# Rotary products added in SBUF before the transpose, in an attention and FFN kernel on eight cores

### Which function is being tuned?

```python
q = _layernorm(q, qn_g, qn_b)
k = _layernorm(k, kn_g, kn_b)
cos, sin = _rope_tables(s, D, ROPE_BASE)
q = q * cos + _rotate_half(q) * sin
k = k * cos + _rotate_half(k) * sin
...
scores = jnp.einsum('bhqd,bhkd->bhqk', q, k) / jnp.sqrt(jnp.float32(D))
```

### Which lines change?

A new stage `rotate` adds `m2` to `m1` in SBUF, and the transposes for that part then take `tabC` and the sum alone. All 24 parts get a `rotate`, 15 on VectorE and 9 on GpSimd. A second new stage, `biased`, is written but stands in no list, so it never runs. `second` waits for the `rotate` of the turn before it in place of its transposes. The four lists are rewritten. In them GpSimd has 11 `first` (4 before), 9 `second` (7), 4 `wglo` (1) and 10 `hlo` (5), with 2 `fwlo` as before. The `warm` matmuls on an idle tile are as many as before, in other places. The lists are left out here, but for GpSimd's up to its last turn.

```diff
@@ GPSIMD_ORDER
-    lnroot.0 wglo.0.1 lnroot.1 power.0.0 power.0.1 first.0.0 power.0.2 second.0.1 power.1.0 second.0.2 power.1.1
-    power.1.2 second.1.0 power.2.0 power.2.1 fwlo.3 first.2.1 power.2.2 power.3.0 power.3.1 first.3.1 power.3.2
-    second.3.1 power.4.0 power.4.1 first.4.1 power.4.2 power.5.0 power.5.1 second.5.1 power.5.2 power.6.0
-    power.6.1 power.6.2 power.7.0 power.7.1 second.7.0 power.7.2 second.7.1 fwlo.5 froot.0 froot.1 hlo.0.4
...
+    lnroot.0 wglo.0.1 lnroot.1 power.0.0 power.0.1 first.0.0 first.0.1 power.0.2 power.1.0 power.1.1 power.1.2
+    first.1.1 second.1.1 power.2.0 power.2.1 second.2.0 wglo.2.0 power.2.2 second.2.1 first.2.1 power.3.0
+    power.3.1 rotate.2.2 second.3.1 power.3.2 first.3.0 first.3.1 power.4.0 rotate.3.0 rotate.3.2 power.4.1
+    wglo.3.0 wglo.3.1 first.4.0 power.4.2 rotate.4.0 power.5.0 first.4.1 rotate.4.2 power.5.1 power.5.2 fwlo.0
+    second.5.1 power.6.0 power.6.1 first.6.1 second.6.0 power.6.2 fwlo.2 rotate.6.0 power.7.0 power.7.1
+    second.6.2 rotate.6.2 first.7.1 power.7.2 second.7.1 first.7.2 second.7.2 rotate.7.1 rotate.7.2 froot.0
...
@@ rope_ready
-        def rope_ready(eng, t, u):
+        def rope_ready(eng, t, u, sums=False):
             eng.wait_ge(qn_ready, U * t + u + 1)
-            after(eng, turned["turnq"], U * (t - 1) + u + 1)
             if t == 0:
                 eng.wait_ge(*split("tables", u // 2))
+            elif sums and (t - 1, u) in ROTATED:
+                eng.wait_ge(*split("rotate", t - 1, u))
+            else:
+                eng.wait_ge(turned["turnq"], U * (t - 1) + u + 1)
...
         def second(eng, t, u):
-            rope_ready(eng, t, u)
+            rope_ready(eng, t, u, True)
...
+        def rotate(eng, t, u):
+            eng.wait_ge(*split("first", t, u))
+            eng.wait_ge(*split("biased" if (t, u) in BIASED else "second", t, u))
+            n = QC if u < 2 else NB * D
+            eng.tensor_tensor(m1[:, u, 0:n], m1[:, u, 0:n], m2[:, u, 0:n], ALU.add).then_inc(split("rotate", t, u)[0], 1)
...
                 def turn_qk(t, u):
-                    pe.wait_ge(*split("first", t, u))
                     bank = take_turn_bank(("turnq", t, u))
                     heads = range(REP if u < 2 else NB)
-                    for h in heads:
-                        turn_onto(bank[:, h * P:(h + 1) * P], tabC[:, 0, u, :] if u < 2 else tabC[:, 1, h, :], h == 0)
-                    for h in heads:
-                        turn_onto(bank[:, h * P:(h + 1) * P], m1[:, u, h * D:(h + 1) * D], False)
-                    pe.wait_ge(*split("second", t, u))
-                    for h in heads:
-                        mm = turn_onto(bank[:, h * P:(h + 1) * P], m2[:, u, h * D:(h + 1) * D], False)
+                    sources = [(m1, u, "rotate" if (t, u) in ROTATED else "first")]
+                    if (t, u) not in ROTATED:
+                        sources.append((m2, u, "biased" if (t, u) in BIASED else "second"))
+                    clear = True
+                    if (t, u) not in BIASED:
+                        if t == 0:
+                            pe.wait_ge(*split("tables", u // 2))
+                        for h in heads:
+                            mm = turn_onto(bank[:, h * P:(h + 1) * P], tabC[:, 0, u, :] if u < 2 else tabC[:, 1, h, :], h == 0)
+                        clear = False
+                    for m, row, kind in sources:
+                        pe.wait_ge(*split(kind, t, u))
+                        for h in heads:
+                            mm = turn_onto(bank[:, h * P:(h + 1) * P], m[:, row, h * D:(h + 1) * D], clear and h == 0)
+                        clear = False
                     mm.then_inc(turned["turnq"], 1)
```

More of the change, by code:

```diff
@@ L51 @@
 SHARED = ("wglo", "wolo", "fwlo", "rwlo", "mixlo", "orest", "klo", "hlo", "diff", "xyadd", "wgsum", "tables", "first",
-          "second")
+          "second", "biased", "rotate")
 STEPS = {"tables": 5}
@@ L95 @@
 TENSOR_ORDER = stages_of("""
[L96 to L115, removed]
@@ L116 @@
-    down.3.7
+    warm.11 turnx.0 warm.11 project.0.0 project.0.1 warm.7 turnx.1 project.0.2 project.1.0 warm.9 warm.2
+    turnq.0.0 warm.2 turnq.0.1 project.1.1 project.1.2 turnq.0.2 warm.5 warm.2 scores.0.0 scores.0.1 project.2.0
+    project.2.1 scores.0.2 turnp.0.0 turnq.1.0 turnq.1.1 turnq.1.2 project.2.2 sums.0.0 project.3.0 scores.1.0
+    turnp.0.1 turnp.0.2 scores.1.1 project.3.1 scores.1.2 turnq.2.0 turnq.2.1 project.3.2 sums.0.1 turnq.2.2
+    project.4.0 turnp.1.0 scores.2.0 scores.2.1 turnp.1.1 turnp.1.2 out.0 project.4.1 scores.2.2 turnq.3.0
@@ new lines @@
+    turnq.3.1 turnq.3.2 project.4.2 sums.1.0 turnp.2.0 sums.1.1 scores.3.0 turnp.2.1 scores.3.1 project.5.0
+    turnp.2.2 turnq.4.0 out.1 scores.3.2 turnq.4.1 sums.2.0 project.5.1 project.5.2 turnq.4.2 sums.2.1
+    scores.4.0 scores.4.1 turnp.3.0 project.6.0 turnp.3.1 turnp.3.2 sums.3.0 out.2 scores.4.2 project.6.1
+    turnq.5.0 project.6.2 turnq.5.1 turnq.5.2 sums.3.1 turnp.4.0 scores.5.0 turnp.4.1 turnp.4.2 project.7.0
+    sums.4.0 out.3 scores.5.1 project.7.1 scores.5.2 sums.4.1 turnq.6.0 project.7.2 turnq.6.1 turnp.5.0
@@ new lines @@
+    turnq.6.2 out.4 turnp.5.1 turnp.5.2 sums.5.0 scores.6.0 scores.6.1 sums.5.1 turnq.7.0 scores.6.2 turnq.7.1
+    turnq.7.2 out.5 turnp.6.0 turnp.6.1 scores.7.0 turnp.6.2 scores.7.1 fturn.0 sums.6.0 sums.6.1 up.0.0
+    scores.7.2 up.0.1 out.6 turnp.7.0 turnp.7.1 turnp.7.2 up.0.2 up.0.3 down.0.0 sums.7.0 down.0.1 sums.7.1
+    up.0.4 down.0.2 out.7 up.0.5 up.0.6 down.0.3 down.0.4 fturn.1 up.0.7 down.0.5 up.1.0 up.1.1 down.0.6
+    down.0.7 up.1.2 down.1.0 up.1.3 down.1.1 up.1.4 rturn.0.0 down.1.2 up.1.5 down.1.3 up.1.6 down.1.4 up.1.7
@@ new lines @@
+    down.1.5 proj.0.0 down.1.6 down.1.7 proj.0.1 proj.0.2 rturn.1.0 warm.4.1 warm.8.1 rout.0 proj.1.0 warm.4.1
+    rturn.0.1 proj.1.1 proj.1.2 key.0.0 key.0.1 key.0.2 rout.1 key.0.3 cr.0 val.0.0 rturn.1.1 val.0.1 val.0.2
+    val.0.3 key.1.0 key.1.1 key.1.2 cr.1 fturn.2 key.1.3 val.1.0 up.2.0 up.2.1 up.2.2 val.1.1 up.2.3 down.2.0
+    down.2.1 up.2.4 val.1.2 val.1.3 down.2.2 up.2.5 down.2.3 up.2.6 down.2.4 fturn.3 up.2.7 down.2.5 down.2.6
+    up.3.0 up.3.1 up.3.2 down.2.7 up.3.3 down.3.0 down.3.1 up.3.4 down.3.2 up.3.5 up.3.6 down.3.3 up.3.7
@@ L117 @@
+    down.3.4 down.3.5 down.3.6 down.3.7
 """)
 SCALAR_ORDER = stages_of("""
[L119 to L142, removed]
+    wgsum.0.1 wghi.0.0 xhi.0 wghi.0.1 wghi.1.0 square.0.0 wohi.0 square.0.1 normalise.0.0 xhi.1 normalise.0.1
@@ new lines @@
+    wohi.1 square.0.2 wghi.1.1 vhi.0 square.1.0 fwhi.0 fwhi.1 normalise.0.2 normalise.1.0 fwhi.2 qhi.0.0
+    square.1.1 qhi.0.1 square.1.2 qhi.0.2 vhi.1 fwhi.3 normalise.1.1 wghi.2.0 normalise.1.2 exps.0.0 square.2.0
+    exps.0.1 square.2.1 phi.0.0 normalise.2.0 qhi.1.0 qhi.1.1 normalise.2.1 qhi.1.2 exps.0.2 square.2.2 ohi.0.0
+    vhi.2 fwhi.4 square.3.0 normalise.2.2 phi.0.1 exps.1.0 wghi.2.1 square.3.1 normalise.3.0 phi.0.2 qhi.2.0
+    qhi.2.1 normalise.3.1 square.3.2 exps.1.1 vhi.3 qhi.2.2 ohi.0.1 exps.1.2 phi.1.0 normalise.3.2 square.4.0
@@ new lines @@
+    exps.2.0 phi.1.1 wghi.3.0 phi.1.2 normalise.4.0 square.4.1 exps.2.1 qhi.3.0 exps.2.2 qhi.3.1 qhi.3.2
+    wghi.3.1 ohi.1.0 normalise.4.1 square.4.2 phi.2.0 ohi.1.1 vhi.4 square.5.0 phi.2.1 exps.3.0 phi.2.2 exps.3.1
+    normalise.4.2 qhi.4.0 normalise.5.0 exps.3.2 ohi.2.0 qhi.4.1 square.5.1 qhi.4.2 wohi.2 square.5.2 ohi.2.1
+    vhi.5 normalise.5.1 phi.3.0 normalise.5.2 square.6.0 phi.3.1 phi.3.2 exps.4.0 ohi.3.0 normalise.6.0
+    square.6.1 qhi.5.0 exps.4.1 exps.4.2 qhi.5.1 square.6.2 qhi.5.2 normalise.6.1 ohi.3.1 vhi.6 phi.4.0
@@ new lines @@
+    square.7.0 phi.4.1 phi.4.2 exps.5.0 normalise.6.2 ohi.4.0 exps.5.1 square.7.1 normalise.7.0 wohi.3 ohi.4.1
+    qhi.6.0 exps.5.2 square.7.2 qhi.6.1 qhi.6.2 normalise.7.1 phi.5.0 vhi.7 phi.5.1 phi.5.2 ohi.5.0
+    normalise.7.2 exps.6.0 ohi.5.1 exps.6.1 qhi.7.0 qhi.7.1 qhi.7.2 exps.6.2 phi.6.0 fwhi.5 phi.6.1 phi.6.2
+    rwhi.0 fxhi.0 ohi.6.0 exps.7.0 ohi.6.1 exps.7.1 exps.7.2 silu.0.0 silu.0.1 hhi.0.0 rwhi.1 phi.7.0 phi.7.1
+    silu.0.2 phi.7.2 hhi.0.1 rwhi.2 silu.0.3 rwhi.3 ohi.7.0 hhi.0.2 ohi.7.1 hhi.0.3 silu.0.4 silu.0.5 hhi.0.4
@@ new lines @@
+    rwhi.4 hhi.0.5 silu.0.6 fxhi.1 silu.0.7 rwhi.5 hhi.0.6 hhi.0.7 silu.1.0 silu.1.1 hhi.1.0 rwhi.6 silu.1.2
+    hhi.1.1 hhi.1.2 silu.1.3 silu.1.4 hhi.1.3 rshift.0.0 silu.1.5 hhi.1.4 mixhi.0.0 hhi.1.5 silu.1.6 hhi.1.6
+    mixhi.0.1 silu.1.7 hhi.1.7 mixhi.0.2 wexp.0 rtanh.0 rshift.1.0 ohat.0 mixhi.1.0 mixhi.1.1 mixhi.1.2
+    rshift.0.1 wexp.1 mixhi.0.3 rtanh.1 ksilu.0.0 khi.0.0 ohat.1 ksilu.0.1 mixhi.0.4 khi.0.1 ksilu.0.2 khi.0.2
+    ksilu.0.3 khi.0.3 rshift.1.1 ctanh.0 mixhi.1.3 mixhi.1.4 ksilu.1.0 khi.1.0 ksilu.1.1 fxhi.2 ksilu.1.2
@@ L143 @@
+    khi.1.1 silu.2.0 hhi.2.0 ctanh.1 silu.2.1 silu.2.2 hhi.2.1 khi.1.2 hhi.2.2 silu.2.3 ksilu.1.3 khi.1.3
+    hhi.2.3 silu.2.4 hhi.2.4 silu.2.5 silu.2.6 hhi.2.5 fxhi.3 hhi.2.6 silu.2.7 hhi.2.7 silu.3.0 silu.3.1 hhi.3.0
```

(64 more changed lines are left out.)

12 lines of the change are left out of this document (10 added, 2 removed).

### What did one profiled run look like?

The page is one execution under the profiler, slowest core; times in us unless marked ns, Lnnn a source line. Parts: engine busy times, 40 slices in busy tenths (PEclk is TensorE's granted clock), DMA queues, the critical chain, the costliest instruction groups (busy, mean ns, idle before and its releaser), DMA issues.

```text
span 282.8 us, 5627 instructions; the slowest of 8 cores (281.4 to 282.8 us)
## 1 busy us (share of the span) xinstructions
PE 267.8 (95%) x1998; PEld 242.1 (86%) x2001; DVE 212.6 (75%) x443; ACT 183.6 (65%) x595; POOL 81.0 (29%) x94
## 2 busy tenths in 40 slices
...
GB/s 142 314 320 307 66 63 2 1 2 0 3 1 74 3 0 3 38 38 0 0 218 269 0 2 2 0 2 0 0 0 3 1 2 0 2 0 2 37 2 37
DMA packets 5291, 13.87 MB, mean 49 GB/s; under 512 B 656, under 2 KB 1936, under 8 KB 5264
## 3 DMA queue, kind: packets, MB, share of 16 engines
...
## 4 chain that ended last, share of the span: by engine, by line
PE 67%; ACT 10%; DVE 8%; DMA 5%; POOL 5%; issue 3%; SPq 1%; POOLq 0%; ACTq 0%; DVEq 0%
PE bank L199 56%; PE bank L575 6%; PE bank L602 3%; DMA rw_raw<-w_rwkv 3%; DMA wg_raw<-w_group 2%; POOL rstd L926 2%; ACT sq L787 2%; ACT qn L808 2%; ACT probs L833 2%; POOL ve L924 1%; PE bank L588 1%; PE bank L540 1%; ACT L847 1%; DVE qT_lo L1004 1%; ACT qn L754 1%
## 5 line engine op out<-in xcount | busy, mean ns | idle before, releaser
L199 PE MATMUL bank<-xT_hi,fw_hi 128*128 128x256 f32 x128 | 36.3, 283 | 0.2 <-DVE xT_lo L1073 0.2
L199 PE MATMUL bank<-xT_lo,fw_hi 128*128 128x256 f32 x128 | 35.9, 280 | 0.0
L199 PE MATMUL bank<-xT_hi,fw_lo 128*128 128x256 f32 x128 | 35.8, 280 | 0.0
L833 ACT ACTIVATE probs<-bank,negmax 128x128 f32<-128x128 f32 (+1 forms) x64 | 27.0, 459 | 2.3 <-DVE negmax L1032 2.0
L847 ACT ACTIVATE f_h<-bank 128x256 f32<-128x256 f32 x32 | 12.3, 384 | 23.5 <-PE bank L199 21.2
L808 ACT ACTIVATE qn<-bank,rstd 128x128 f32<-128x128 f32 x80 | 24.2, 419 | 2.4 <-POOL rstd L926 1.1
L926 POOL TENSOR_TENSOR rstd<-ve,half 128x4 f32<-128x4 f32 (+1 forms) x24 | 24.5, 1019 | 1.9
L924 POOL TENSOR_TENSOR ve<-ssum,deps 128x4 f32<-128x4 f32 (+1 forms) x24 | 11.6, 483 | 46.0 <-ACT sq L787 46.0
L199 PEld LDWEIGHTS bank<-xT_hi,fw_hi 128*128 128x128 f32 x128 | 24.1, 188 | 0.6 <-DVE xT_lo L1073 0.6
L1079 DVE TENSOR_TENSOR f_h<-f_h,bank 128x256 f32<-128x256 f32 x32 | 13.3, 417 | 14.9 <-ACT f_h L847 14.8
L199 PEld LDWEIGHTS bank<-xT_hi,fw_lo 128*128 128x128 f32 x128 | 24.1, 189 | 0.0
...
## 6 DMA issues: line engine op xcount, KB each, us to landing
...
```

The lines of the kernel that those rows point to most:

```text
L199: mm = pe.matmul(out, lhs[a], rhs[b], start=first and n == 0, stop=last and n == 2, skip_group_check=True)
L833: a = act.activation(probs[:, u, h * keys:(h + 1) * keys], bank[:, h * keys:(h + 1) * keys], ACT.Exp, bias=negmax[:, r:r + 1], accum_out=r ...
```

### What were the times without the change?

| | before |
|---|---|
| median of 3 runs | 284.85 us (284.62 to 285.45) |
| the profiled execution | 284.59 us, span 282.8 us on its slowest core |
| TensorE matmul busy | 267.8 us (95%) |
| VectorE busy | 212.6 us (75%) |
| ScalarE busy | 183.6 us (65%) |
| GpSimd busy | 81.0 us (29%) |
| attention | up to about 150 us of the span |

### What was predicted before the run?

The prediction took TensorE to bound the kernel from about 47 us to the attention's end. Gain 6.5 us, less 1.8 us lost (1.3 early, 0.5 GpSimd waits), took 4.7 us off 284.85 us: 280.2 us, range 277.6 to 284.4 us.

### Did it help?

New time over old: 0.9762, so faster.

The changed kernel took 278.19 us (277.88 to 278.34, 4 runs) against 284.85 us (284.62 to 285.45): 6.66 us less, ratio 0.9762 (0.9745 to 0.9779).

A forecast was written before the change was run, and what follows sets the result against it.

The forecast's parts named there:

- TensorE is the bound from turn 2 on, so 60 transposes at 0.109 us bring 6.5 us: Turns 2 to 7: TensorE bounds the kernel, so removing 60 transposes, priced from twelve taking 1.31 us, saves 6.5 us.
- The 20 transposes of turns 0 and 1 bring little: Turns 0 and 1: TensorE waits for other engines there, so removing 20 transposes brings little.
- 1.3 us lost at the start: Turns 0 and 1: six VectorE additions, about 4 us of work, stand between products and transposes, losing 1.3 us.
- VectorE's load in turns 2 to 7 falls by some 3 us: Turns 2 to 7: VectorE gets 9 additions but gives up 12 other pieces first, so its load falls some 3 us.
- GpSimd, which gains 26 us, has room: Turns 2 to 7: GpSimd gains about 26 us over some 90 us; its 6 of 20 us busy leave room.
- about 1 us of work leaving VectorE in turns 0 and 1: Turns 0 and 1: about 1 us of work moves off VectorE, against about 4 us of additions.
- 0.5 us for waits on GpSimd's slower pieces: Waits on GpSimd's slower pieces were put at 0.5 us lost; an equal-size product takes 1402 ns there, 733 on VectorE.
- The sum, 6.5 - 1.8 = 4.7 us: Whole kernel: 6.5 us gained less 1.8 us lost gives 4.7 us off 284.85 us.
- The way to a slower kernel, an addition on the path in each turn: All 8 turns: a 1.4 us GpSimd addition replaces 1.1 us of transposes; 3.7 us longer; slower by over 0.3%: 0.11.

### Why was the prediction right in its direction and too small in its sum?

The kernel became 6.66 us faster, from 284.85 to 278.19 us. The forecast was 280.2 us, 2.0 us above the time, and its range of 277.6 to 284.4 us held it.

The main cause is the TensorE time of the transposes taken out of turns 2 to 7 (of the attention's eight, 0 to 7), where TensorE is the bound. With 60 transposes of zeros put back there, and all else as changed, the kernel took 284.18 us: 6.0 of the 6.66 us were gone. The removal pays because the additions reach TensorE in time under the rewritten lists. With the old lists and the same 24 additions the kernel took 295.71 us (all on VectorE) or 298.16 us (all on GpSimd), and the new lists with all the old transposes took 285.13 us (a single time), no better than before. Neither half brings the gain, as far as my places for the additions in the old lists go; the two together do.

Step by step:

- **TensorE is the bound from turn 2 on, so 60 transposes at 0.109 us bring 6.5 us.** Right but for a tenth. Putting them back cost 6.0 us, 0.100 us for each. The step length read from twelve transposes in a row on the chain of waits was a good price. In the changed kernel turn 2's transposes start at 53.44 us, while the chain runs through ScalarE and VectorE from 50 to 64 us, which may be why the average is lower; this wasn't isolated.
- **The 20 transposes of turns 0 and 1 bring little.** Right: putting those back took the kernel to 278.67 us, 0.5 us.
- **1.3 us lost at the start, because the addition lengthens the chain there.** The size was near, the reason was wrong. At the first transposes of turn 1 the changed kernel is 1.5 us behind, but the new lists without any addition are 2.7 us behind. The delay belongs to the lists. VectorE, which now takes the statistics of the second sequence earlier, splits the first transposed input (`xT_lo`) at 14.80 us in the changed kernel, where it was 12.94 us. TensorE waits 1.7 us for it, and 1.9 us in the kernel with the new lists alone; in the kernel before, its records have no such wait.
- **VectorE's load in turns 2 to 7 falls by some 3 us, and GpSimd, which gains 26 us, has room.** From the first transposes of turn 2 to those ahead of the FFN, on core 4, VectorE's busy time fell by 1.3 us (80.7 to 79.4) and GpSimd's rose by 28 us (30.2 to 58.5). The forecast also had about 1 us of work leaving VectorE in turns 0 and 1; there three products leave it and three others come.
- **0.5 us for waits on GpSimd's slower pieces.** The cause was wrong. TensorE waited 0.2 us for additions, and that one was on VectorE; GpSimd's room sufficed. What it did wait for from 40 to 80 us were the normalised probabilities from VectorE, 1.3 us in two waits, and the forecast had no term for them.
- **The sum, 6.5 - 1.8 = 4.7 us.** This is where the forecast fell short: it had no term for the end of the attention, although the rewritten lists were part of the change. In the stretch from the first to the second FFN transposes, which holds none of the removed transposes, the changed kernel took 26.04 us on core 4 where the kernel before took 28.78. The old list of ScalarE put the first two silu stages between the last exponentials, and so loaded function tables three times there, at 1283 ns each, in place of once. With those two stages moved behind the exponentials in the kernel before, and the stages that depend on them, it took 283.06 us, 2.0 us less. Of the 2.7 us that core 4 wins in this stretch, about 1 us is another thing: in the kernel before, ScalarE there waited 1.7 us for weights still on their way, and the new list takes those casts later. These gains cover what the lists lose at the start, so about the transposes' 6.0 + 0.5 us is what was left in the end. That the time lies so near the forecast is in part luck: a loss with another cause than was forecast was made good by a gain that was not in the sum.
- **The way to a slower kernel, an addition on the path in each turn.** It was real with the old lists, and mispriced: 10.7 us (additions on VectorE) and 13.3 us (on GpSimd), not 3.7. TensorE waited 4.6 and 5.9 us for the additions directly. It also waited for other work that came late, and after stretches of 5 us in which it was busy 1.50 and 1.56 us it was granted 0.50 of full speed for the next 5 us.

That the table loads cost time in the old list is what the Trainium skill would lead one to expect: its page "ScalarE: Activation LUTs", section "Table sets: the hidden batching unit", tells to batch activations by table set. The trace agrees with the duration that the section "What ACT_TABLE_LOAD costs" has there, about 1283 ns.

What stays open: which of the rewritten lists keeps the additions off TensorE's path. The traces show only that in the new ones it hardly waits for them, and in my two placements in the old ones it waits 4.6 and 5.9 us for them directly.
